# Sines of key-query differences built as products on TensorE, with each block's third pieces taken by GpSimd

### What does this kernel compute?

```python
diff = q[:, :, :, None, :] - k[:, :, None, :, :]          # per head: 256 x 256 x 16
near0 = jnp.abs(diff) < 1e-08
safe = jnp.where(near0, jnp.float32(1.0), diff)
s = jnp.where(near0, R, jnp.sin(R * safe) / safe)
score = jnp.prod(s, axis=-1)                              # product over the 16 channels of a head
a4 = score ** 4
attn = a4 / (jnp.sum(a4, axis=-1, keepdims=True) + EPS)
out = jnp.einsum('bhqk,bhkd->bhqd', attn, v)
```

### What was edited?

The sine of a difference becomes sin(q)cos(k) - cos(q)sin(k), so that a numerator tile leaves PE as a finished sine. For each block ACT takes sines and cosines of the reduced arguments once (`sines`, `amounts`, `cosines`, into PSUM), and three bf16 pieces each of the arguments, the sines and the cosines are made: first and second piece by ACT (`take_piece`), what is left after the first by DVE out of PSUM (`leave`), the third by POOL from SBUF (`third_piece`). Of the nine products of two pieces six are kept (`TERMS`), for two products of functions: 12 rows a half, 24 rows and a guard in a numerator matmul where there were 10. The four sines of a unit on ACT go; `first_num` becomes a copy. The pairs of PSUM are dealt out anew, and so is the order in every slot. The division of the attention's output (`divide_o`) moves from two instructions on DVE to sixteen on ACT. In all 12 DMAs to store a block become 20, and 8 to load a head become 10.

```diff
-ROWS = KSIDE + NPIECE + 1
+TERMS = [(0, 0), (0, 1), (0, 2), (1, 0), (1, 1), (2, 0)]
+NTERM = 2 * len(TERMS)
+PLACES = [[[(0, 1, 3)], [(3, 1, 2)], [(5, 1, 1)]], [[(0, 3, 2), (5, 1, 1)], [(1, 3, 2)], [(2, 1, 1)]]]
+ROWS = [2 * NTERM + 1, KSIDE + NPIECE + 1]
...
-PAIR = {"dB": 0, "nB": 0, "n0": 1, "dC": 1, "nC": 1, "d0": 2, "dA": 2, "nA": 2}
+PAIR = {"nB": 0, "nC": 0, "d0": 1, "dB": 1, "dC": 1, "n0": 2, "nA": 2, "dA": 2}
...
-            def third_piece(b, s):
-                pool.wait_ge(piece_made[s][1], b + 1)
-                wait(pool, piece_out[s][2], 32 * b)
-                nc.gpsimd.tensor_tensor(piece[s][2][:, :, :], left[s][:, :, :], piece[s][1][:, :, :],
-                                        ALU.subtract).then_inc(piece_made[s][2], 1)
+            def third_piece(b, n):
+                pool.wait_ge(left_made[n], b + 1)
+                pool.wait_ge(piece_made[n], 3 * b + 2)
+                wait(pool, piece_out[n], OUT_SIGNALS[n] * b)
+                nc.gpsimd.tensor_tensor(piece[n][2][:, :, :], left, piece[n][1][:, :, :], ALU.subtract).then_inc(piece_made[n], 1)
...
+                if r in (7, 10, 12) and 0 < p + 1 < B:
+                    third_piece(p + 1, {7: 0, 10: 1, 12: 2}[r])
...
+            def cosines(b):
+                act.wait_ge(folded, b + 1)
+                if b:
+                    act.wait_ge(piece_made[1], 3 * b + 3)
+                o = block_ps(b, 2)
+                nc.scalar.activation(o[:, 0:L], arg[:, 0, :], ACT.Sin, bias=right_col[:, 0:1])
+                nc.scalar.activation(o[:, L:2 * L], arg[:, 1, :], ACT.Sin, bias=right_col[:, 1:2], scale=-1.0).then_inc(trig_made[1], 1)
...
-                nc.scalar.activation(num[u // 2 % 2][:, u % 2, :], pair[PAIR["n0"]][:, :], ACT.Sin).then_inc(act_done["n0"], 1)
-            def sines(u, c):
-                a = pair[PAIR[c]]
-                act.wait_ge(filled[c], u + 1)
-                nc.scalar.activation(a[:, :], a[:, :], ACT.Sin).then_inc(act_done[c], 1)
+                nc.scalar.activation(num[u // 2 % 2][:, u % 2, :], pair[PAIR["n0"]][:, :], ACT.Copy,
+                                     scale=LANE_SCALE).then_inc(act_done["n0"], 1)
...
+            def leave(b, n):
+                dve.wait_ge(piece_made[n], 3 * b + 1)
+                a = block_ps(b, n)
+                wait(dve, piece_made[(2, 0, 1)[n]], 3 * b + (3 if n else 0))
+                nc.vector.scalar_tensor_tensor(left.rearrange("p s t -> p (s t)"), a, 1.0,
+                                               piece[n][0][:, :, :].rearrange("p s t -> p (s t)"),
+                                               ALU.mult, ALU.subtract).then_inc(left_made[n], 1)
...
-                dve.wait_ge(act_done[c], u + 1)
+                dve.wait_ge(filled[c], u + 1)
...
+                if 0 <= u + 2 < NUNIT:
+                    if u % 2 == 0:
+                        pe.wait_ge(op_in[(u + 2) // 2 % NOP], 160 * ((u + 2) // 2 // NOP + 1))
+                    fill(u + 2, "n0", taken["dA"], u + 2)
```

More of the change, by code:

```diff
@@ L124, in build @@
         magic_col = sb("magic_col", [P, 2])
+        right_col = sb("right_col", [P, 2])
         prep = sb("prep", [P, 8, L])
-        arg = [prep[:, 2 * s:2 * s + 2, :] for s in range(2)]
-        left = [prep[:, 4 + 2 * s:6 + 2 * s, :] for s in range(2)]
-        turns = sb("turns", [P, 2, L])
-        piece = [[sb(f"piece{s}_{p}", [P, 2, L], BF16) for p in range(NPIECE)] for s in range(2)]
+        arg = prep[:, 0:2, :]
+        turns = prep[:, 2:4, :]
+        left = prep[:, 4:6, :]
+        piece = [[sb(f"piece{n}_{p}", [P, 2, L], BF16) for p in range(NPIECE)] for n in range(3)]
         k_op = [sb(f"k_op{i}", [P, 4, L], BF16) for i in range(NOP)]
@@ L476, in _ @@
             layer_scale("in", 0)
-            first_left(0, 1)
-            third_piece(0, 1)
+            for n in range(3):
+                third_piece(0, n)
             for u in range(-4, 2):
@@ L562, in keep_values, with divide_o @@
                                bank[SIDE][:, u * C:(u + 1) * C].rearrange("p (g d) -> p g d", g=H)).then_inc(v_taken, 1)
-            def first_piece(b, s):
-                act.wait_ge(arg_made[s], b + 1)
-                wait(act, piece_out[s][0], 32 * b)
-                nc.scalar.copy(piece[s][0][:, :, :], arg[s][:, :, :]).then_inc(piece_made[s][0], 1)
-            def second_piece(b, s):
-                act.wait_ge(left_made[s], b + 1)
-                wait(act, piece_out[s][1], 32 * b)
-                nc.scalar.copy(piece[s][1][:, :, :], left[s][:, :, :]).then_inc(piece_made[s][1], 1)
-            def half_turns(b):
-                act.wait_ge(arg_made[1], b + 1)
-                nc.scalar.activation(turns[:, :, :], arg[1][:, :, :], ACT.Identity, bias=magic_col[:, 0:1],
-                                     scale=1.0 / PI).then_inc(turned, 1)
-            def whole_turns(b):
-                act.wait_ge(turned, b + 1)
-                nc.scalar.activation(turns[:, :, :], turns[:, :, :], ACT.Identity, bias=magic_col[:, 1:2]).then_inc(whole, 1)
+            def divide_o(b, u):
+                act.wait_ge(o_chain, 2 * b + 2)
+                wait(act, nrm_turned["o"], b)
+                for g in range(H):
+                    mm = nc.scalar.activation(nrm["o"][:, u, g * DH:(g + 1) * DH], o_raw[:, b * H + g, u, 0:DH], ACT.Copy,
+                                              scale=o_rec[:, g, u:u + 1])
+                mm.then_inc(nrm_made["o"], 1)
             def gate_exp(b):
@@ new lines, in side @@
+                b = p + 1
+                if 0 < b < B:
+                    if at in ((2, 1), (2, 2)):
+                        normalise("in", b, place - 1)
+                    if at == (4, 1):
+                        keep_turned("in", b)
+                    if at == (5, 1):
+                        keep_args(b)
+                    if at == (5, 2):
+                        half_turns(b)
+                    if at == (5, 3):
+                        whole_turns(b)
+                    if at == (5, 4):
+                        take_piece(b, 0, 0)
+                    if at == (6, 3):
+                        take_piece(b, 0, 1)
+                    if at == (9, 2):
+                        sines(b)
+                    if at == (9, 3):
+                        take_piece(b, 1, 0)
+                    if at == (10, 1):
+                        take_piece(b, 1, 1)
+                    if at == (10, 2):
+                        amounts(b)
+                    if at == (10, 3):
+                        cosines(b)
+                    if at == (10, 4):
+                        take_piece(b, 2, 0)
+                    if at == (12, 2):
+                        take_piece(b, 2, 1)
@@ L994, in _, with times_num @@
             clip_args(0)
-            dve.wait_ge(piece_made[0][0], 1)
-            nc.vector.tensor_tensor(left[0][:, :, :], arg[0][:, :, :], piece[0][0][:, :, :], ALU.subtract).then_inc(left_made[0], 1)
-            dve.wait_ge(left_made[0], 1)
-            dve.wait_ge(piece_made[0][1], 1)
-            nc.vector.tensor_tensor(piece[0][2][:, :, :], left[0][:, :, :], piece[0][1][:, :, :],
-                                    ALU.subtract).then_inc(piece_made[0][2], 1)
-            def times_num(u, c, before, scale=1.0):
-                dve.wait_ge(act_done[c], u + 1)
+            for n in range(3):
+                leave(0, n)
+            def times_num(u, c, before):
+                dve.wait_ge(filled[c], u + 1)
                 dve.wait_ge(before, u + 1)
                 n = num[u // 2 % 2][:, u % 2, :]
-                nc.vector.scalar_tensor_tensor(n, pair[PAIR[c]][:, :], scale, n, ALU.mult, ALU.mult).then_inc(taken[c], 1)
+                nc.vector.scalar_tensor_tensor(n, pair[PAIR[c]][:, :], 1.0, n, ALU.mult, ALU.mult).then_inc(taken[c], 1)
             def times_den(u, c, before):
```

470 lines of the change are left out of this document (252 added, 218 removed).

### Where does the old version spend its time?

The page is one execution under the profiler, slowest core; times in us unless marked ns, Lnnn a source line. Parts: engine busy times, 40 slices in busy tenths (PEclk is TensorE's granted clock), DMA queues, the critical chain, the costliest instruction groups (busy, mean ns, idle before and its releaser), DMA issues.

```text
span 1410.3 us, 17379 instructions
## 1 busy us (share of the span) xinstructions
PE 1089.1 (77%) x4820; PEld 518.9 (37%) x4820; DVE 1114.6 (79%) x1434; ACT 1110.2 (79%) x1691; POOL 1093.4 (78%) x862
## 2 busy tenths in 40 slices
PE   5577776777777777767776778677777899999998
PEld 3122322322232223223332323222222566666676
DVE  1899899889988998899889989998988465664343
ACT  2799898899889988998898999899888665553333
POOL 3499999999999899999999999999989755541000
PEclk9999999999999999999999999999999999999999
DMA  3300000000000000000000000000000000000000
GB/s 75 104 9 29 9 7 25 14 9 8 24 14 8 6 26 13 10 11 21 12 6 18 17 8 9 19 17 8 6 3 3 1 1 3 1 1 2 8 9 16
DMA packets 29078, 20.80 MB, mean 15 GB/s; under 512 B 6572, under 2 KB 25622, under 8 KB 28982
## 3 DMA queue, kind: packets, MB, share of 16 engines
q1 hardware_dynamic: 28364, 19.35, 4.9%
q10 hardware_dynamic: 618, 0.34, 0.1%
HBM read 12.33 MB, written 7.34 MB: 14 GB/s over the span
## 4 chain that ended last, share of the span: by engine, by line
PE 36%; POOL 20%; ACT 17%; issue 14%; DVE 10%; DMA 0%; ACTq 0%; SPq 0%; POOLq 0%; DVEq 0%
PE pair L1381 8%; POOL eight L441 6%; ACT pair L690 6%; DVE den L1014 5%; PE pair L1540 4%; PE pair L1528 4%; POOL eight L468 4%; DVE num L1007 4%; ACT den L677 4%; POOL head L441 3%; PE pair L1223 3%; PE pair L1393 3%; POOL eight L472 3%; PE pair L1353 2%; PE pair L1475 2%
## 5 line engine op out<-in xcount | busy, mean ns | idle before, releaser
L1381 PE MATMUL pair<-q_op,k_op 10*128 10x512 bf16 x2048 | 562.0, 604 | 274.7 <-DVE den L1014 115.2
L1014 DVE SCALAR_TENSOR_TENSOR den<-pair,den 128x1024 f32<-128x1024 f32 x384 | 457.0, 1217 | 57.4 <-PE pair L1381 54.9
L1007 DVE SCALAR_TENSOR_TENSOR num<-pair,num 128x1024 f32<-128x1024 f32 x384 | 454.2, 1216 | 48.5 <-ACT pair L690 44.3
L690 ACT ACTIVATE pair<-pair 128x1024 f32<-128x1024 f32 x384 | 384.7, 1013 | 34.7 <-PE pair L1381 32.1
L1381 PEld LDWEIGHTS pair<-q_op,k_op 10*128 10x128 bf16 x2048 | 102.4, 100 | 660.5 <-DVE den L1014 256.7
L441 POOL TENSOR_TENSOR eight<-den 128x1024 f32<-128x1024 f32 x64 | 150.9, 2358 | 48.7 <-DVE den L1014 48.7
L677 ACT ACTIVATE den<-pair 128x1024 f32<-128x1024 f32 x128 | 130.4, 1018 | 57.4 <-PE pair L1381 56.9
L441 POOL TENSOR_TENSOR head<-eight 128x512 f32<-128x512 f32 x128 | 163.9, 1280 | 10.0
L468 POOL TENSOR_TENSOR eight<-eight 128x1024 f32<-128x1024 f32 x64 | 153.6, 2400 | 5.0 <-ACT eight L696 5.0
L441 POOL TENSOR_TENSOR eight<-num 128x1024 f32<-128x1024 f32 x64 | 151.2, 2363 | 1.0 <-DVE num L1007 1.0
L472 POOL TENSOR_TENSOR eight<-eight 128x1024 f32<-128x1024 f32 x64 | 150.7, 2355 | 0.0
(11 more groups left out here) (209 smaller groups left out, 1499.4 us busy)
## 6 DMA issues: line engine op xcount, KB each, us to landing
k_op<-k_pieces SPq DMA_DIRECT2D x254, 12.0 KB
q_op<-q_pieces SPq DMA_DIRECT2D x252, 12.0 KB
q_pieces<-piece SPq DMA_DIRECT2D x48, 64.0 KB, 1.5
k_pieces<-piece SPq DMA_DIRECT2D x48, 64.0 KB, 1.6
xs<-in_x SPq DMA_DIRECT2D x16, 64.0 KB, 2.2
w_sb<-in_w SPq DMA_DIRECT2D x1, 1024.0 KB
out<-h SPq DMA_DIRECT2D x4, 256.0 KB, 2.3
q_op<-in_q_rows SPq DMA_DIRECT2D x16, 40.0 KB
```

Of the source, the lines that this page charges most:

```text
L690: nc.scalar.activation(a[:, :], a[:, :], ACT.Sin).then_inc(act_done[c], 1)
L1007: nc.vector.scalar_tensor_tensor(n, pair[PAIR[c]][:, :], scale, n, ALU.mult, ALU.mult).then_inc(taken[c], 1)
L1014: nc.vector.scalar_tensor_tensor(d, pair[PAIR[c]][:, :], 1.0, d, ALU.mult, ALU.mult).then_inc(taken[c], 1)
L1381: mm = nc.tensor.matmul(a[:, t * 512:(t + 1) * 512], k_op[j][r:r + ROWS, lane, par * P:(par + 1) * P], q_op[j][r:r + ROWS, :, lane, :], st ...
```

### What were the times without the change?

| what | value |
|---|---|
| time before, median of 3 runs | 1414.41 us (1413.29 to 1414.66) |
| the profiled execution, its own time | 1412.12 us |
| its span, first to last instruction | 1410.3 us |
| busy in the span: PE, DVE, ACT, POOL | 1089.1, 1114.6, 1110.2, 1093.4 us |
| granted TensorE clock | 1.000 |

### Faster or slower?

Faster: a run takes 2.5% less time than it did.

| | before | after |
|---|---|---|
| median of the runs of one session | 1413.85 us (1411.4 to 1414.66, 4 runs) | 1377.34 us (1377.2 to 1378.58, 4 runs) |
| span of the profiled execution | 1410.3 us | 1375.4 us |
| until POOL's first fold | 54.08 us | 62.33 us |
| stage, first fold to last fold | 1036.6 us | 991.5 us |
| second phase, last fold to the end | 319.65 us | 321.54 us |

The ratio is 0.9747, with a 95% interval of 0.973 to 0.9763. The page of the kernel after, beside the earlier trace rows: ACT has lost 306 us of work, POOL and DVE hardly any.

What follows compares the result with a forecast made beforehand. A ring of waits among nearly full POOL, ACT and DVE bounded the kernel. From 1412.1 us, beginning +6 and stage -43.6 (8 subtractions, 35 waits) gave 1374.5 profiled; the median 2.3 higher, 1377 us, range 1357 to 1399.

Steps and rivals of the forecast that it cites:

- POOL sets the pace, with a floor of 978 us in the stage: Stage: POOL has the most to do; its heads, layer scales, third pieces and small additions sum to 978 us.
- the rival in which DVE and PE keep the pace: Stage: plain heads stay near 15.3 us or side work costs more; block 129 to 131 us, total 1401; chance 0.2.
- Two microseconds of waits a block: Stage: POOL idles 2 us in each of 7.8 blocks, 15 us in all, where it idled 6.2 a block.
- the lead: Steady stage: DVE has the next head's `dC` ready some 4.5 us early, covering what the slots take in turn.
- The clamp at 0.4 us: First block's preparation: the clip of the reduced arguments on DVE was priced at 0.4 us.
- POOL never waiting: Rival for the stage: the lead covers everything, stage 58.6 us less, total 1360 us; chance 0.2.
- `leave` and the reduction at 0.69 us: Block preparation on DVE: four instructions with one PSUM operand at 0.69 us each, 2.8 together; at worst 2.74 each.
- ACT's standing at the cosines and mutual waits: Block preparation: ACT's cosines wait about 2.4 us for POOL's third piece; with mutual waits up to 11, 4.5 covered.
- The slower rival: Stage: POOL and ACT hold each other up, 6.5 us in each of 7 blocks, total 1423 us; chance 0.1.
- First fold at 60: Beginning: the first block's longer preparation puts POOL's first fold at 60 us, 6 later (4 to 10).
- The second phase at 0: After POOL's last fold: work unchanged, so no change in time; over 5 us of movement would show the forecast wrong.
- The sum: Whole kernel: 1412.1 + 6 - 43.6 = 1374.5 us for the profiled execution, median 2.3 above, so 1377.

Runs made afterwards that it cites:

- kernel 1: The changed kernel with DVE's clamp of the reduced arguments left out; 1366.01 us, ratio to before 0.9677.
- Kernel 3: The changed kernel with every third piece computed twice on POOL, once into a tile nobody reads; 1397.15 us, ratio to before 0.9897.
- Kernel 5: The changed kernel with the last block's attention-output division back on DVE as two multiplications; 1376.25 us, ratio to before 0.9748.
- Kernels 4 and 8: The changed kernel with the first two sets' third pieces on DVE, clamp kept (1372.89 us) or also left out (1359.74 us).
- kernel 9: The changed kernel with the attention-output division back on DVE in every block; 1387.26 us, ratio to before 0.983.
- kernel 2: The changed kernel with the clamp reading PSUM and standing one place later, behind `leave`; 1369.39 us, ratio to before 0.9702.

### Why was the prediction right, and where it was not?

The forecast was 1377 us; 1377.34 was measured. The mechanism holds: without ACT's sines POOL runs nearly without waits. Of the 45 us by which the stage shortened, POOL's waits for DVE give 27.5 (39.3 to 11.8) and its busy time 13.1 (967.8 to 954.7). That the sum came out to 0.3 us is luck, since it rests on errors that cancel.

- **POOL sets the pace, with a floor of 978 us in the stage.** Held: kernel 1, with 1.1 us of waits left, takes 980.3. Kernel 3 speaks against the rival in which DVE and PE keep the pace: work added to POOL came through.
- **Two microseconds of waits a block.** Held in size: 11.8 us in all, where 15 were taken. The reason was wrong: it is not PE's once-a-block work that eats the lead at many places; some 10.5 of the 11.8 us stand at one place, behind one DVE instruction. That an allowance of 15 met them is luck.
- **The clamp at 0.4 us: the term of DVE's work that was mis-sized.** The one price that the prediction gives for it is 0.4 us, for the first block; for the others it is part of DVE's small work. This is the shortest value of the earlier trace rows and the median too, though the same row gives 2618 ns as the longest. The short value was not that of an idle POOL: in six of the seven later blocks of the kernel before the clamp came up just ahead of a POOL instruction, not inside one.

```profile
503.31 0.41 DVE L869 TENSOR_SCALAR prep<-prep 128x512 f32<-128x512 f32 x1
503.41 1.44 POOL L441 TENSOR_TENSOR head<-eight 128x512 f32<-128x512 f32 x1
```

The new order put it inside one, and it took 2.16 us. Leaving it out shortens the stage by 11.2 us (991.5 to 980.3 in kernel 1), more than any other error of the sum. That is also why POOL never waiting was not what came out.
- **`leave` and the reduction at 0.69 us.** Held: 0.68 us beside POOL.
- **The Trainium skill, "SBUF — State Buffer", section "Who interferes with whom",** which I had used for the two-input instructions, also says that `tensor_scalar` can enter a two-port mode, and that there the one that issues first keeps the shared ports for the whole instruction while "the other **fully blocks**". The trace agrees on the clamp: 0.43 us alone, and behind POOL its end 0.28 to 0.29 us after the end of POOL's instruction in all seven blocks.
- **ACT's standing at the cosines and mutual waits.** POOL waits for no piece in the steady blocks, and ACT's 82 us a block (77 forecast) leave it off the path. The slower rival had no place.
- **First fold at 60.** It came at 62.33. The last piece was made at 35.92 (36.3 forecast), but SP's queue stood behind: its last six stores, 0.43 to 0.49 us each, were issued until 38.45, and the loads began at 39.72. The first fill was 1.7 us late. The first head took 16.9 us, 16 forecast; 0.35 of it stand behind a layer scale on POOL, since `den` was ready at 61.98.
- **The second phase at 0.** It grew by 1.9 us. I counted the sixteen scalings as covered by the lead, which they are in the stage; the last block's have no lead. Kernel 5 shows 1.7 us of it.
- **The sum.** Against the terms: beginning +2.3, stage -1.5, second phase +1.9, together 2.7 us above the 1374.5 forecast for the profiled execution, which took 1377.2. The median then stood 0.1 us above it and not 2.3, which gave the difference back.
- **The Trainium skill, "GPSIMD Engine Reference", section "Performance versus the Vector engine".** By the rule that elementwise work stays on DVE I had put 24 us of floor on the choice of POOL for the third pieces. Kernels 4 and 8 moved two thirds of them, 16.2 us: 3.8 and 5.7 us came back, the rest as waits for DVE, which is nearly as full as POOL. The direction of the rule agrees; its size as a floor does not carry over.

### What carries over to other kernels?

When two engines are both over 90% busy, price a moved or added instruction at its duration beside the other engine, not at its shortest. A row whose shortest and longest lie far apart tells that something can hold the instruction. Its median says only how often the old order held it, so with a new order look at what the other engine will be doing when it comes up, or put the longest into the range. Before moving work off the engine that sets the pace, look at the one that would take it, and at the place: work that stands just ahead of a wait comes back as a longer wait. And work moved to an idle engine must be followed to its last instance: there the engine may not be idle any more.

### What did the runs show of the hardware?

- The clamp, a DVE instruction from SBUF to SBUF, is held by POOL's instruction or holds it, by which came first. In the kernel after it ended 0.28 to 0.29 us after the POOL instruction under way, in all seven blocks, and so took 1.21 to 2.42 us. Coming up between two of them it took 0.41 us, in six blocks of the kernel before and in five of kernel 9, and the POOL instruction that started 0.09 to 0.11 us after it took 1.43 to 1.44 us where the median of its kind is 1.27.
- The granted clock of TensorE fell in some executions at the passage to the second phase, and not in others. In kernel 2 the engine ran at 1.00 until 1060 us; PE was busy for 6.89 of 10 us, 2.80 of 6, then more, and then:

```profile
1060.00:1065.00 5.00, 2.52 (x10) 2.44 (x11) 0.52 (x1) 1.96 (x7) 4.52 (x11) 0.72 0.00 0
...
1075.00:1080.00 5.00, 5.00 (x20) 3.02 (x21) 1.88 (x5) 1.85 (x7) 1.39 (x1) 0.58 0.00 0
```

The means lie between 1.2 GHz (0.5) and 2.4 GHz (1.00). The kernel after, with much the same work (2.68 of 6 us, then more, then 2.73 of 5), stayed at 1.00. Second phases at 1.00 took 321.3 and 321.5 us, those at 0.98 to 0.99 took 322.0 to 323.7, with the division on ACT in all of them; so a change of 1 to 2 us in this kernel is read from windows at the same clock, not from the medians. What decides whether the clock falls stays open.
